# The next sequence's projections ahead of this sequence's C: one change to the scan stage of a two-layer tower

## What was changed

The next sequence's input turn, u products, convolution and silus go ahead of C on all engines. The scan then has no convolution in it; the product for the next dt goes into the scan's last round, ahead of the last `y_within`, and its reading on VectorE in front of `read_y`, so that softplus follows the decays' exponentials. u is turned to token-major form right behind y. The gated rows no longer lie in `u_pad` but in `b_tok` and `u_end`, which is why the readings of `b_tok` wait for the split of the gated rows. The gating silus of z go behind C too. The diff is cut to its core.

```diff
         u_tok_uses, b_tok_uses = uses("u_tok", TT, "act"), uses("b_tok", TT - 1, "act")
...
-        each = b_uses + y_uses + c_uses + out_uses + tok_uses + ahead + scan_uses
+        each = b_uses + y_uses + u_tok_uses + ahead + c_uses + out_uses + b_tok_uses + scan_uses
...
+        def gated_row(f):
+            return b_tok[:, f, :] if f < TT - 1 else u_end[:, :]
...
# GpSimd, step
+                if not last:
+                    norm(s + 1)
                 wait(pool, a_split, s, 1)
...
-                        if not last:
-                            norm(s + 1)
...
+                        if s:
+                            wait(pool, g_split, s - 1, IB)
                         pool.tensor_tensor(heads(u_end[:, :]), ...
# ScalarE, step
-                for m in range(2, IB):
-                    take(at(s, f"b{m}"), bT[:, m, :], ACT.Copy)
+                take(at(s, "b2"), bT[:, 2, :], ACT.Copy)
+                if not last:
+                    normalise(s + 1)
+                take(at(s, "b3"), bT[:, 3, :], ACT.Copy)
                 if s:
                     y_turned(s - 1)
+                for c in range(TT):
+                    take(at(s, f"u_tok{c}"), u_tok[:, c, :], ACT.Copy)
+                if not last:
+                    turn(s)
+                    pad_in(s)
+                if s:
+                    for f in range(IB):
+                        gated_hi(s - 1, f)
                 wait(act, sums_done, s, 1)
                 act.activation(decays[:, :, :, :], sums[:, :, :, :], ACT.Exp).then_inc(decays_done.sem, 1)
...
                 for m in range(IB):
-                    if s:
-                        gated_hi(s - 1, m)
                     take(at(s, f"c{m}"), cT[:, m, :], ACT.Copy)
                 if not last:
-                    normalise(s + 1)
-                for c in range(TT):
-                    take(at(s, f"u_tok{c}"), u_tok[:, c, :], ACT.Copy)
+                    for m in range(IB):
+                        silu(s, m)
+                for m in range(IB):
+                    gate(s - 1 if s else None, m, slot)
+                if s:
+                    wait(act, g_split, s - 1, IB)
                 for c in range(TT - 1):
                     take(at(s, f"b_tok{c}"), b_tok[:, c, :], ACT.Copy)
-                if not last:
-                    turn(s)
-                    pad_in(s)
...
                 if not last:
-                    for m in range(IB):
-                        silu(s, m)
                     take(at(s, f"z{IB - 1}"), z[:, 1 - slot, IB - 1, :], ACT.Copy)
-                    for m in range(IB):
-                        gate(s, m, 1 - slot)
# VectorE, step
                     for f in range(IB):
                         gated(s - 1, f)
+                if not last:
+                    turn(s)
+                    for m in range(2):
+                        conv(s, m)
+                if s:
+                    for f in range(IB):
+                        gated_low(s - 1, f)
+                if not last:
+                    for m in range(2, IB):
+                        conv(s, m)
+                if s:
+                    add_out(s - 1)
                 wait(dve, decays_done, s, 1)
...
-                    add_out(s - 1)
-                if not last:
-                    turn(s)
-                    conv(s, 0)
-                    conv(s, 1)
...
-                            if i == 1:
-                                conv(s, 2)
-                            if i == 3:
-                                conv(s, 3, (0, 1))
-                            if i == 5:
-                                conv(s, 3, (2,))
+                            u_low(s, c)
...
+                        if i == HALVES and not last:
+                            read_dt(s + 1)
                         read_y(c - 1)
...
-                if not last:
-                    for m in range(IB):
-                        u_low(s, m)
# TensorE, step
-                from_u(s, "c", cw_hi, cw_lo)
-                if s:
-                    out_product(s - 1)
...
+                token_major("u_tok", u, TT)
                 if not last:
                     turn(s)
+                    u_tiles(s)
+                from_u(s, "c", cw_hi, cw_lo)
+                if s:
+                    out_product(s - 1)
+                wait_read(pe, ring, *at(s, f"b{IB - 1}"))
+                token_major("b_tok", bT, TT - 1)
...
                 log_decays(0)
                 log_decays(1)
-                if not last:
-                    u_tiles(s)
...
                         b_dot_c(i)
+                    elif not last:
+                        dt_product(s + 1)
                     if i:
                         y_within(i - 1)
...
                 if not last:
                     z_tile(s, IB - 1)
-                    dt_product(s + 1)
```

More of the change, by code:

```diff
@@ L1753, in mamba_phase @@
         y_uses, out_uses = uses("y", IB, "act"), uses("out", TT // 2, "dve")
-        tok_uses = uses("u_tok", TT, "act") + uses("b_tok", TT - 1, "act")
+        u_tok_uses, b_tok_uses = uses("u_tok", TT, "act"), uses("b_tok", TT - 1, "act")
         z_uses, old_uses = uses("z", IB, "act"), uses("y_old", TT - 1, "dve")
@@ L1757, in mamba_phase @@
                      + z_uses[3:4])
-        first = [("first_" + use, reader) for use, reader in b_uses + c_uses + tok_uses + ahead + scan_uses]
-        each = b_uses + y_uses + c_uses + out_uses + tok_uses + ahead + scan_uses
+        first = [("first_" + use, reader) for use, reader in b_uses + u_tok_uses + ahead + c_uses + b_tok_uses + scan_uses]
+        each = b_uses + y_uses + u_tok_uses + ahead + c_uses + out_uses + b_tok_uses + scan_uses
         closing = ([("last_" + use, reader) for use, reader in y_uses + out_uses])
-        end = b_uses + y_uses + c_uses + out_uses + tok_uses + old_uses + closing
+        end = b_uses + y_uses + u_tok_uses + c_uses + out_uses + b_tok_uses + old_uses + closing
         ring = Ring(ctx, nc, "ssm_ps", 2, ahead + z_uses + first, each, end, skipped=each)
@@ L1994, in pad_in @@
                         wait(act, conv_part, s, (m + 1) * (CONV - 1))
-                    if s:
-                        wait(act, g_split, s - 1, m + 1)
                     act.activation(u_pad[:, m, PAD:], ps[:, ring.bank(*place), :], ACT.Copy)
@@ L2017, in y_turned @@
                 for f in range(IB):
-                    take(of_tail(s, f"y{f}"), u_pad[:, f, PAD:], ACT.Identity, bias=ln_w[:, 1, f:f + 1],
+                    take(of_tail(s, f"y{f}"), gated_row(f), ACT.Identity, bias=ln_w[:, 1, f:f + 1],
                          scale=ln_w[:, 0, f:f + 1])
@@ L2022, in gated_hi @@
                 wait(act, g_gated, s, f + 1)
-                act.activation(g_hi[:, f, :], u_pad[:, f, PAD:], ACT.Copy).then_inc(g_hi_done.sem, 1)
+                act.activation(g_hi[:, f, :], gated_row(f), ACT.Copy).then_inc(g_hi_done.sem, 1)
             def pair_state(s, c):
@@ L2041, in _ @@
                 silu(None, m)
-            for m in range(IB):
-                gate(None, m, 0)
             def step(s, slot, last):
@@ L2126, in turn, with conv @@
                                       ALU.subtract).then_inc(ring.free["dve"], 1)
-            def conv(s, m, taps=range(CONV - 1)):
+            def conv(s, m):
                 wait_read(dve, ring, *of_next(s, f"u{m}"))
-                for tap in taps:
+                for tap in range(CONV - 1):
                     if tap:
@@ L2142, in gated @@
                 wait(dve, z_done, s, f + 1)
-                dve.tensor_tensor(u_pad[:, f, PAD:], u_pad[:, f, PAD:], z[:, s % 2, f, :], ALU.mult).then_inc(g_gated.sem, 1)
+                dve.tensor_tensor(gated_row(f), gated_row(f), z[:, s % 2, f, :], ALU.mult).then_inc(g_gated.sem, 1)
             def gated_low(s, f):
                 wait(dve, g_hi_done, s, f + 1)
-                dve.tensor_tensor(g_lo[:, f, :], u_pad[:, f, PAD:], g_hi[:, f, :], ALU.subtract).then_inc(g_split.sem, 1)
+                dve.tensor_tensor(g_lo[:, f, :], gated_row(f), g_hi[:, f, :], ALU.subtract).then_inc(g_split.sem, 1)
             def add_out(s):
@@ L2173, in _, with read_dt @@
                 u_low(None, m)
-            def step(s, slot, last):
+            def read_dt(s):
                 wait(dve, dt_summed, s, 1)
@@ L2178, in step @@
                                   ALU.add).then_inc(dt_raw_done.sem, 1)
+            read_dt(0)
+            def step(s, slot, last):
                 if not last:
@@ L2202, in step @@
                     dve.tensor_copy(decay_state[part, :, :], by_pair[:, :, :, r]).then_inc(decay_state_done.sem, 1)
-                if s:
-                    for f in range(IB):
-                        gated_low(s - 1, f)
-                    add_out(s - 1)
-                if not last:
-                    turn(s)
-                    conv(s, 0)
-                    conv(s, 1)
                 wait(dve, decay_state_done, s, 2)
@@ L2386, in step, with token_major @@
```

(11 more changed lines are left out.)

## The computation

```python
def _forward(hidden_states, in_proj_w, conv_w, conv_b, A_log, dt_w, dt_b, B_w, C_w, D, ln_w, ln_b, out_proj_w):
    xz = hidden_states @ in_proj_w.T
    x, z = jnp.split(xz, 2, axis=-1)                      # 512 + 512 features
    x_conv = causal depthwise conv of x, 4 taps, + conv_b
    x = jax.nn.silu(x_conv)                               # "u" in the kernel
    dt = jax.nn.softplus(x @ dt_w.T + dt_b)               # 8 heads
    Bm = (x @ B_w.T).reshape(B_, L, NHEADS, D_STATE)
    Cm = (x @ C_w.T).reshape(B_, L, NHEADS, D_STATE)
    A = -jnp.exp(A_log)
    def step(h, inp):                                     # over the tokens
        h = exp(A * dt_t) * h + dt_t * B_t * x_t
        y_t = einsum('bhpn,bhn->bhp', h, C_t) + D * x_t
        return h, y_t
    y = _layernorm(y, ln_w, ln_b) * jax.nn.silu(z)
    return y @ out_proj_w.T
```

## The kernel as it stood

| | |
|---|---|
| time, median of 3 | 4103.97 us (4101.28 to 4111.83) |
| the profiled execution's own time | 4114.01 us |
| its span | 4112.2 us |
| busy: TensorE, weight loads | 3571.6 us (87%), 2797.8 us (68%) |
| busy: VectorE, ScalarE, GpSimd | 2346.8 (57%), 2198.5 (53%), 2003.9 us (49%) |
| mean granted TensorE clock | 0.935 of full |
| the step of one sequence in the state-space layer | 2378.6 to 2463.9 us of the span, 85.3 us |
| steady steps, 1962 to 3152 us of the span: TensorE busy, granted clock | 1118.07 of 1190.00 us, 0.94 |

### One profiled run, no edit

How to read it: one execution, slowest core, us unless ns; L and a number is a source line. 1 busy time by engine, 2 the same in 40 slices (tenths; PEclk the granted TensorE clock), 3 DMA queues, 4 the chain that set the end, 5 groups by cost and what they waited for, 6 DMA issues and landing times. The chain is left out here.

```text
span 4112.2 us, 63970 instructions
## 1 busy us (share of the span) xinstructions
PE 3571.6 (87%) x23104; PEld 2797.8 (68%) x23167; DVE 2346.8 (57%) x5740; ACT 2198.5 (53%) x3862; POOL 2003.9 (49%) x1855
## 2 busy tenths in 40 slices
PE   6699999996878577758999999999999599999998
PEld 5355555564666466646777777777777488888887
DVE  2577777774676577754444554445544577345554
ACT  1355565564666466655555455555555244456564
POOL 4667776750333255533334433344333455727775
PEclk9799999998999799978999999999999799999999
DMA  3455555552222111120000000000000343534442
GB/s 72 99 116 125 117 119 119 121 111 75 67 77 72 52 42 42 42 67 9 11 11 21 11 11 11 11 21 11 11 11 8 114 145 110 64 106 150 161 142 86
DMA packets 191474, 285.27 MB, mean 69 GB/s; under 512 B 24929, under 2 KB 172456, under 8 KB 182456
## 3 DMA queue, kind: packets, MB, share of 16 engines
q1 hardware_dynamic: 173800, 211.84, 20.7%
q0 software_dynamic: 17360, 69.34, 5.5%
HBM read 189.32 MB, written 93.39 MB: 69 GB/s over the span
## 5 line engine op out<-in xcount | busy, mean ns | idle before, releaser
L717 DVE CUSTOM_DVE_ANT_0 att_masked<-att_ps_s,att_mask_wide 128x512 f32<-128x512 f32 (+3 forms) x1024 | 453.3, 484 | 136.8 <-PE att_ps_s L835 109.9
L595 ACT ACTIVATE att_weights<-att_ps_t 128x512 f32<-128x512 f32 x640 | 365.4, 598 | 203.0 <-PE att_ps_t L852 202.3
L2806 ACT ACTIVATE moe_hid<-moe_ps_hid,moe_b_col 128x512 f32<-128x512 f32 x264 | 181.6, 688 | 307.4 <-PE moe_ps_hid L85 304.8
L83 PE MATMUL moe_ps_out<-moe_w_hi,moe_hid_hi 128*128 128x256 f32 x1056 | 302.9, 287 | 31.1 <-DVE moe_hid_lo L2921 31.0
L2921 DVE TENSOR_TENSOR moe_hid_lo<-moe_hid,moe_hid_hi 128x512 fp32r<-128x512 f32 x264 | 197.6, 754 | 188.9 <-ACT moe_hid_hi L2809 188.4
L85 PE MATMUL moe_ps_out<-moe_w_hi,moe_hid_lo 128*128 128x256 f32 x1056 | 299.3, 283 | 0.0
L84 PE MATMUL moe_ps_out<-moe_w_lo,moe_hid_hi 128*128 128x256 f32 x1056 | 298.6, 283 | 0.4 <-issue 0.4
L850 PE MATMUL att_ps_t<-att_q_rows,att_k_rows 98*128 98x512 bf16 (+3 forms) x1024 | 278.3, 311 | 1.2 <-ACT att_weights L595 1.2
L835 PE MATMUL att_ps_s<-att_k_rows,att_q_rows 96*128 96x512 bf16 (+3 forms) x1024 | 255.3, 312 | 18.4 <-DMA att_k_rows<-att_heads 15.3
L1929 POOL TENSOR_TENSOR ssm_a_tri_hi<-ssm_triangles,ssm_a_hi 128x512 fp32r<-128x512 f32 x128 | 142.7, 1115 | 241.0 <-DVE ssm_a_lo L2190 151.8
L1420 POOL TENSOR_TENSOR ffn_sq_acc<-ffn_sq_acc,ffn_hid_sq 128x512 f32<-128x512 f32 x112 | 156.6, 1399 | 184.5 <-ACT ffn_hid_sq L1475 181.8
(11 more groups left out here) (396 smaller groups left out, 11269.1 us busy)
## 6 DMA issues: line engine op xcount, KB each, us to landing
att_heads<-att_head_split SPq DMA_DIRECT2D x64, 384.0 KB, 2.5
att_k_rows<-att_heads SPq DMA_DIRECT2D x192, 128.0 KB
att_q_rows<-att_heads SPq DMA_DIRECT2D x32, 384.0 KB, 4.6
h<-att_h SPq DMA_DIRECT2D x16, 512.0 KB, 6.0
att_q_rows<-att_heads SPq DMA_DIRECT2D x32, 256.0 KB, 5.5
attended<-att_xb SPq DMA_DIRECT2D x16, 512.0 KB, 2.9
mlp_x<-attended SPq DMA_DIRECT2D x16, 512.0 KB, 3.8
mlp_res<-h SPq DMA_DIRECT2D x16, 512.0 KB, 4.8
```

Of the source, the lines that this page charges most:

```text
L83: pe.matmul(out, w_hi, x_hi, start=first, stop=False, skip_group_check=shared_bank)
L595: act.activation(weights[:, n % PT_SLOTS, :], ps_t[:, n % BANKS_T, :], ACT.Exp).then_inc(exp_done, 1)
L717: done = dve.tensor_tensor_reduce(masked[:, n % 3, at:at + size], bank[:, at:at + size], mask_wide[:, SEQ - size:SEQ], 1.0, -3.0e38, ALU.a ...
L2806: act.activation(hid[:, h % RING, :], ps_hid[:, h % RING, :], ACT.Relu, bias=b1_col[:, n % 3, k:k + 1])
```

## A guess before measuring

TensorE was taken to bound the layer, idling about 5 us in each 85.3 us step. 6.2 us removed against 4.8 idle and 2.3 clock added gave +0.9 us a step, times 15 +14 us: 4118 us, range 4062 to 4155.

## Measured

The kernel needs nearly the same time, 0.22% more.

The change made the kernel slightly slower: 4112.52 us (4104.27 to 4123.30, 12 runs) against 4103.85 us (4099.31 to 4111.83, 12 runs), a ratio of 1.0022, 95% interval 1.0014 to 1.0031. The forecast was 4118 us, and of its three cases (faster, within 0.3%, slower) the one that came, within 0.3%, was the one it had given the least chance, 0.26.

The account below looks back on a forecast made before the run.

Parts of the forecast that it names:

- the turn without cover: Between input turn and next u: TensorE waits for VectorE's subtraction, formerly covered by two decay products; 1.7 us with handovers.
- the bank behind ScalarE's silus and gates: Behind C: ScalarE's 7.6 us run delays emptying the first turned B, so TensorE idles 1.7 us for that bank.
- the last z ahead of B: At the next B's first tile: it waits for the last z tile's reading, formerly hidden by the dt product; 0.9 us.
- Its fourth: At the third C tile: an added wait of about 0.5 us behind gated halves and exponentials.
- 1.35 us at the dt product: At the dt product: the wait for the last silu goes, as the silus now end long before; 1.35 us a step.
- 1.97 us at the scan's start: At the scan's start: TensorE's idle while ScalarE still emptied u goes; the prediction put it at 1.98 us.
- VectorE's convolution leaving the scan brings nothing: In the scan: removing VectorE's convolution gains nothing, since no TensorE wait there ended on it.
- low clock removed: Slow clock gone at the scan's start, some 1.7 us, and behind the dt product, 1.2 us of 1.3 us lost.
- low clock added by the turn's gap and the bank's: At the two new gaps, which resemble the one that halved the clock: a charge of 2.3 us a step.
- its sum of +0.9 us: Per step: 6.2 us removed against 4.8 us idle and 2.3 us clock added; times 15, +14 us.
- the clock hold through the dt product and both gaps: Faster case: 6.2 + 1 us go and 4.8 come, 15 x 2.4 = 36 us less, 4068 us; chance of faster 0.35.
- The run on ScalarE: Behind C: table load, eight silus and four gates in one run, 7.6 us without the copy of z inside.

Follow-up runs that it names:

- the kernel with all three edits: Against the changed kernel: gates between C's readings, first two decay products behind the input turn, dt product behind the last z tile; 4105.38 us, 0.9987 of the kernel before.

## Afterwards

### Why the prediction was nearly right, and which of its terms were not

**The main cause of the outcome.** The kernel became 8.7 us slower because the changed order traded three waits of TensorE for three like them. Gone are those of the dt product for the last silu (1.35 us a step), of a decay product for ScalarE's exponential (1.29) and of the scores for VectorE (0.68). New are that for the PSUM bank of the third turned B tile (1.74), that for the subtraction of the turned input (1.41) and that for the reading of the last z tile (0.69). So TensorE idles 5.29 us a step instead of 5.14, its time at the lower clock stays too, 10.24 and 10.52 us, and it lies on denser work, so that busy time rose by 0.79 us. The largest of the three new waits, with the low clock that follows it, keeps the change from winning: ScalarE does a table load, eight silus and four gates in one run of 7.6 us behind C, and the third turned B tile waits for the bank that it empties only then. With just the four gates and the table load moved between C's readings the kernel took 4069.31 us, 43 us less than the change and 0.9902 of the kernel before. With the gates moved only behind the turned B the wait moved with them, to 2.76 us, and the kernel took 4161.16 us. That wait is not the only one that was large enough for this: with the dt product alone put back behind the last z tile, which takes the 0.69 us away, the kernel took 4086.64 us, 0.9945 of the kernel before.

**The new waits were the right ones.** The prediction named the turn without cover (1.7 us; it measured 1.41), the bank behind ScalarE's silus and gates (1.7; 1.74) and the last z ahead of B (0.9; 0.69). Its fourth, 0.5 us at C's third tile behind the gated halves and exponentials, measured 0.03 us. In sum 3.9 us, not 4.8.

**The removed waits were the right ones, but one had another cause.** 1.35 us at the dt product and 1.97 us at the scan's start disappeared as it said, but for 0.22 us that came back ahead of the decay products. It put the whole 1.97 us down to ScalarE, and said that VectorE's convolution leaving the scan brings nothing because no wait of TensorE ended on it. The rows of before show otherwise: ScalarE's first exponential ended at 2432.06, but VectorE was in its convolution until 2433.16 and only then made the product with the scores, on which the 0.68 us wait ended.

```profile
2427.18 5.98 DVE L2133 SCALAR_TENSOR_TENSOR ssm_u<-ssm_u_pad,ssm_conv_w,ssm_u 128x512 f32<-128x512 f32 x6 [3.06 <-ACT ssm_u L1998]
2433.08 0.68 DVE L2217 TENSOR_TENSOR ssm_decay<-ssm_decay,ssm_ps_scores 128x512 f32<-128x512 f32 x1
```

The sum is not touched by this, since the wait was counted. The prediction did not count the small waits in the ring, which fell by 0.4 to 0.6 us a step.

**The clock terms failed, in both directions.** The prediction credited 2.9 us a step for low clock removed (1.7 at the scan's start, 1.2 behind the dt product) and charged 2.3 us for low clock added by the turn's gap and the bank's, a gain of 0.6 us. The time at the lower clock didn't fall at all, and busy time rose by 0.79 us. The stretch at the scan's start did go, but one nearly as long came behind the turned B (4.0 and 3.4 us a step); the one behind the dt product stayed at 6.3 us; and the bare turn brought 0.9 us. Taking its waits alone the prediction was 1.3 us a step too high, and in the clock about 1.4 us too low. The two errors cancelled, and its sum of +0.9 us met the measured +0.94 us by luck. The step that failed was to price each gap by one like it. What a gap costs depends on what follows within the low stretch. With the two decay products put between the turn and u, idle time rose by 0.12 us a step only, but a second wait of 1.53 us fell into the slow stretch behind the first, the clock stood at 0.51 for 10.5 us, and the kernel took 4172.64 us. The clock stood at 0.53 for 3.5 us on back-to-back decay products right behind 2.1 idle us, and was at 0.99 in the next 3.5 us, with TensorE busy throughout. The Trainium skill, TensorE: Matmul & The Clock Gate, Part 1, states that the default is the throttled state and activity releases it; that rise agrees with it.

**The ends of the layer.** The prediction took 15 equal steps. The fifteen distances between sequences grew by 12.2 us, the first of them by 2.0, but the last sequence became 4.4 us shorter: it has neither next u nor silus, and of the three new waits its list has 0.2 us. That is most of the way from the forecast 4118 us to the measured 4112.52.

**The way to a faster kernel that it named** was that the clock hold through the dt product and both gaps, 4068 us. With the gates moved the kernel took 4069.31 us, but that is no proof of its sum: one of the gaps was gone there, and some 5 us a step of low clock were still left.

**The run on ScalarE was sized rightly.** The prediction took 7.6 us for it from the silus and gates of before, with one table load inside, and it measured 7.6 us. The table load before the silus took 1.28 us and the one before the exponentials again 1.28 us. The Trainium skill, ScalarE: Activation LUTs, What ACT_TABLE_LOAD costs, states about 1.28 us for the load, and the trace agrees; it adds a drain of about 1.38 us, of which these rows show nothing, since the load starts 0.02 us behind the reading ahead of it and the first silu starts at 2429.04, 0.01 us behind the load's end at 2429.03.

### What to carry to other kernels

When work moves on the engine that empties PSUM banks, lay the run that it makes there (table loads included) beside what the matmul engine has to do before it needs the next bank; put only the work there that depends on that point, and fill the engine's idle slots ahead of it with the rest. Four gates and their table load moved into such slots were worth 43 us. Count low clock apart from waits. The kernel in which waits of 1.74 and 1.53 us stood close behind each other had steps of 88.81 us, as long as those of the kernel with one wait of 2.76 us there (88.77), though its TensorE idled 0.7 us less a step; no run had one wait of the two's sum. So a product that only covers a wait elsewhere is worth its place only if it leaves no new gap near another.

### What the runs showed that was not expected

- Busy time follows slow time. Between the kernels with the least and the most of it (4.84 and 17.64 us a step), busy time rose from 78.23 us (77.91 and the 0.32 us of matmuls without a record) to 83.39 us for the same matmuls: (83.39 - 78.23) / (17.64 - 4.84) = 0.40 us for each us at the lower clock. The other kernels lie within 0.5 us of that line.
- The length of a step sticks. Three kernels, the one before, the changed one with its dt product behind the last z, and that one with the gates between C's readings and the decay products behind the turn as well, had steps of 85.3 us time after time (85.33 to 85.35 us in ten neighbouring steps of the last), although they idled 5.14, 4.48 and 3.30 us. The second of them held it for nine steps only and then had some of 83.0 to 85.7 us. The changed kernel's steps were not equal but went round in fours: 89.4, 85.8, 85.0 and 84.5 us, the longest with 17 us at the lower clock, also behind the turn, and the shortest with 6.8. The Trainium skill, TensorE: Matmul & The Clock Gate, Part 1, calls the gate's window free-running, not tied to the kernel; a step that drifts against such a beat would show this round, but no run here changed the drift by itself, so the reason stays open.
- A shorter wait need not show in the time: the kernel with all three edits idled 2.0 us a step less than the change and was only 7 us faster, and its ten runs reached from 4068 to 4110 us.
